# A state loop laid out as 4 state groups by 32 channels instead of 128 channels

## The edit

The 128 partitions of a step now hold 4 groups of 4 states (Q) by 32 channels (DL). A sequence still has 32 steps of 128x1024 elements: 4 chunks, 2 pairs of states, 4 sets of 32 channels. GpSimd computes delta and delta*u for all four chunks in one go (`input_chunks`), both go to DRAM (`store_chunk`) and come back spread over the state groups (`spread_chunk`, two buffers each); B and C are spread to 32 partitions per state group. TensorE sums once per four steps: eight matmuls with the 128x32 weights `stack`, each into one of four groups of 32 output columns. `prod` has eight buffers, A_log is loaded by four transfers, and the slots of the woven work are set anew.

```diff
+    Q, DL = 4, 32
+    NG = N // Q
...
-        prod = sb("prod", [P, 2, 2, L])
+        stack = sb("stack", [P, DL])
+        yg = sb("yg", [P, 2, TT, D])
...
-        PAIRS = N // 2
-        STEPS = C * PAIRS
+        PAIRS = NG // 2
+        GROUPS = C * PAIRS
+        STEPS = GROUPS * Q
         DBU = 4
+        PRODS = 2 * Q
         with ExitStack() as own:
             def sb1(name, shape, dt=FP32):
                 return own.enter_context(nc.sbuf_tensor(name, shape, dt))
...
-            delta = sb1("delta", [P, 2, C, L])
+            delta = sb1("delta", [P, C, L])
             du = sb1("du", [P, C, L])
+            delta_rep = sb1("delta_rep", [P, 2, Q, L])
+            du_rep = sb1("du_rep", [P, 2, Q, L])
+            prod = sb1("prod", [P, PRODS, 2, L])
             xd_row = sb1("xd_row", [2 * N + RMAX, L])
-            rows_bc = sb1("rows_bc", [P, N, 2, L])
+            rows_bc = sb1("rows_bc", [P, NG, 2, L])
             dbu = sb1("dbu", [P, DBU, 2, L])
...
+        chunks = nc.dram_tensor("chunk_scratch", [2, C, 2, P, L], FP32, kind="Internal").ap()
...
-        PE_AT = dict(out=(1, 2, 3, 4), T=(5, 7), X=(8, 8, 10, 11), xdbl=16, dt=(18, 18, 19, 19), Z=(23, 24, 25, 26))
-        ACT_AT = dict(xT=(7, 9), u_init=(10, 11, 13, 14), norm=18, u=17, xdbl=19, delta=21, z=(27, 28, 29, 30), zs=31)
-        DVE_AT = dict(gate=0, res=(4, 6), stats=7, conv=(10, 11, 13, 14))
-        POOL_AT = dict(norm=16, delta=27)
+        PE_AT = dict(out=(1, 1, 2, 2), T=(4, 6), X=(6, 6, 8, 9), xdbl=12, dt=(14, 14, 15, 15), Z=(19, 20, 21, 22))
+        ACT_AT = dict(xT=(6, 8), u_init=(8, 9, 11, 12), norm=21, u=14, xdbl=16, delta=17, z=(23, 24, 25, 26), zs=27)
+        DVE_AT = dict(gate=1, res=(4, 6), stats=14, conv=(8, 9, 10, 12))
+        POOL_AT = dict(norm=18, delta=23)
...
-                    (a_log[:, :, :], hbm[p + "A_log"].rearrange("(c p) n -> p c n", p=P)),
...
+                a = hbm[p + "A_log"].rearrange("(m p) (q n) -> q p m n", p=DL, q=Q)
+                for q in range(Q):
+                    sp.dma_start(a_log[DL * q:DL * (q + 1), :, :, :].rearrange("p c i n -> p (c i) n"),
+                                 a[q]).then_inc(w_loaded, 16)
 
...
             def spread_state_rows(g, j):
 
-                src = xdbl[g % 2:g % 2 + 1, 4 * j * L:4 * (j + 1) * L]
-                sp.dma_start(rows_bc[:, 2 * j:2 * j + 2, :, :].rearrange("p n t l -> p (n t l)"),
-                             src.broadcast_to([P, 4 * L])).then_inc(bc_loaded[j], 16)
+                for q in range(Q):
+                    row = 2 * (NG * q + 2 * j) * L
+                    sp.dma_start(rows_bc[DL * q:DL * (q + 1), 2 * j:2 * j + 2, :, :].rearrange("p n t l -> p (n t l)"),
+                                 xdbl[g % 2:g % 2 + 1, row:row + 4 * L].broadcast_to([DL, 4 * L])
+                                 ).then_inc(bc_loaded[j], 16)
+
+            def store_chunk(g, c):
+
+                sp.wait_ge(du_ready, C * g + c + 1)
+                for k, t in enumerate((delta, du)):
+                    sp.dma_start(chunks[g % 2, c, k, :, :], t[:, c, :]).then_inc(dd_stored[c], 16)
+
+            def spread_chunk(g, c):
+
+                sp.wait_ge(dd_stored[c], 32 * (g + 1))
+                last = STEPS * g + 2 * PAIRS * Q * (c // 2) + PAIRS * Q * (c % 2 - 1) if c >= 2 else \
+                    STEPS * (g - 1) + PAIRS * Q * (c + 3)
+                ge(sp, dA_ready, last)
+                ge(sp, dbu_made, last)
+                for k, t in enumerate((delta_rep, du_rep)):
+                    for q in range(Q):
+                        sp.dma_start(t[DL * q:DL * (q + 1), c % 2, :, :],
+                                     chunks[g % 2, c, k, :, :].rearrange("(i p) l -> p i l", p=DL)
+                                     ).then_inc(rep_loaded[c % 2], 16)
+
+            def batch_inputs(g, first):
+
+                store_state_rows(g)
+                for c in range(C):
+                    store_chunk(g, c)
+                spread_chunk(g, 0)
+                for j in range(PAIRS):
+                    if not first:
+                        sp.wait_ge(prod_made, STEPS * g - (PAIRS - j - 1) * Q)
+                    spread_state_rows(g, j)
+                    if j == 0:
+                        spread_chunk(g, 1)
+                spread_chunk(g, 2)
+                spread_chunk(g, 3)
 
             def state_rows(lay):
                 for b in range(B):
-                    g = lay * B + b
-                    store_state_rows(g)
-                    for j in range(PAIRS):
-                        if b:
-                            sp.wait_ge(prod_made, STEPS * g - PAIRS + j + 1)
-                        spread_state_rows(g, j)
+                    batch_inputs(lay * B + b, b == 0)
 
...
+            for q in range(1, Q):
+                pool.wait_ge(stack_made, q - 1) if q > 1 else None
+                nc.gpsimd.tensor_tensor(out=stack[:, :], in0=stack[:, :] if q > 1 else ident[:, 0:DL],
+                                        in1=ident[:, DL * q:DL * (q + 1)], op=ALU.add).then_inc(stack_made, 1)
 
...
-            def add_tail(g):
+            def input_chunks(g):
 
                 pool.wait_ge(ln_ready, g + 1)
+                pool.wait_ge(u_ready, g + 1)
                 for c in range(C):
-                    nc.gpsimd.tensor_tensor(out=half(delta, g)[:, c, :], in0=half(delta, g)[:, c, :],
-                                            in1=half(yz, g)[:, c, :], op=ALU.add).then_inc(delta_ready, 1)
-
-            def chunk_du(g, c):
-
-                pool.wait_ge(delta_ready, C * g + c + 1)
-                pool.wait_ge(u_ready, g + 1)
-                ge(pool, dbu_made, STEPS * (g - 1) + PAIRS * (c + 1))
-                nc.gpsimd.tensor_tensor(out=du[:, c, :], in0=half(delta, g)[:, c, :], in1=half(u, g)[:, c, :],
-                                        op=ALU.mult).then_inc(du_ready, 1)
-                pool.wait_ge(du_ready, C * g + c + 1)
+                    ge(pool, dd_stored[c], 32 * g)
+                    nc.gpsimd.tensor_tensor(out=delta[:, c, :], in0=delta[:, c, :], in1=half(yz, g)[:, c, :],
+                                            op=ALU.add).then_inc(delta_ready, 1)
+                    pool.wait_ge(delta_ready, C * g + c + 1)
+                    nc.gpsimd.tensor_tensor(out=du[:, c, :], in0=delta[:, c, :], in1=half(u, g)[:, c, :],
+                                            op=ALU.mult).then_inc(du_ready, 1)
 
             def input_terms(g, s):
 
-                c, j = divmod(s, PAIRS)
+                c, j, i = s // (PAIRS * Q), s // Q % PAIRS, s % Q
                 if c == 0:
-                    pool.wait_ge(bc_loaded[j], 16 * (g + 1))
+                    pool.wait_ge(bc_loaded[j], 16 * Q * (g + 1))
+                pool.wait_ge(rep_loaded[c % 2], 32 * Q * ((C * g + c) // 2 + 1))
                 ge(pool, scan_done, STEPS * g + s - DBU + 1)
-                nc.gpsimd.tensor_tensor(out=dbu[:, s % DBU, :, :], in0=du[:, c:c + 1, :].broadcast_to([P, 2, L]),
+                nc.gpsimd.tensor_tensor(out=dbu[:, s % DBU, :, :],
+                                        in0=du_rep[:, c % 2, i:i + 1, :].broadcast_to([P, 2, L]),
                                         in1=rows_bc[:, 2 * j:2 * j + 2, 0, :], op=ALU.mult).then_inc(dbu_made, 1)
 
             def mamba(lay):
-                add_tail(lay * B)
+                input_chunks(lay * B)
                 for b in range(B):
                     g = b + lay * B
                     for s in range(STEPS):
                         if b and s == POOL_AT["norm"]:
                             norm_power(g - 1 + lay * B, True)
                         if b < B - 1 and s == POOL_AT["delta"]:
-                            add_tail(g + 1)
-                        if s % PAIRS == 0:
-                            chunk_du(g, s // PAIRS)
+                            input_chunks(g + 1)
                         input_terms(g, s)
...
             def decays(g, s):
 
-                c, j = divmod(s, PAIRS)
-                if j == 0:
-                    act.wait_ge(delta_ready, C * g + c + 1)
+                c, j, q = s // (PAIRS * Q), s // Q % PAIRS, s % Q
+                act.wait_ge(rep_loaded[c % 2], 32 * Q * ((C * g + c) // 2 + 1))
                 ge(act, prod_made, STEPS * g + s - 1)
                 nc.scalar.activation(ring[:, s % 2, 1, 0:1], zero_col[:, :], ACT.Copy)
                 for i in range(2):
-                    a = nc.scalar.activation(ring[:, s % 2, i, i:L], half(delta, g)[:, c, i:L], ACT.Exp,
-                                             scale=a_neg[:, c, 2 * j + i:2 * j + i + 1])
+                    a = nc.scalar.activation(ring[:, s % 2, i, i:L], delta_rep[:, c % 2, q, i:L], ACT.Exp,
+                                             scale=a_neg[:, c, q, 2 * j + i:2 * j + i + 1])
                 a.then_inc(dA_ready, 1)
 
...
-            def state_sum(g, s):
-
-                c, j = divmod(s, PAIRS)
-                pe.wait_ge(prod_made, STEPS * g + s + 1)
```

(79 more changed lines are left out.)

## What the kernel has to compute

```python
x_dbl = jnp.einsum('bld,rd->blr', ut, x_proj_w)        # dt_low, B_var, C_var
delta = jax.nn.softplus(jnp.einsum('blr,dr->bld', dt_low, dt_proj_w) + dt_proj_b)
A = -jnp.exp(A_log)
dA = jnp.exp(delta[..., None] * A)
dBu = delta[..., None] * B_var[:, :, None, :] * ut[..., None]

def step(h, inp):
    da, dbu, c = inp
    h = da * h + dbu
    y = jnp.einsum('bdn,bn->bd', h, c)
    return (h, y)
_, ys = jax.lax.scan(step, h0, (jnp.moveaxis(dA, 1, 0), jnp.moveaxis(dBu, 1, 0), jnp.moveaxis(C_var, 1, 0)))
y = jnp.moveaxis(ys, 0, 1) + ut * D_param
out_z = y * jax.nn.silu(z)
return jnp.einsum('bld,ed->ble', out_z, out_proj_w)
```

## Where the time went without the edit

| | before |
|---|---|
| measured, median of 3 | 2953.61 us |
| profiled execution, its own time | 2953.89 us |
| its span | 2952.1 us |
| VectorE busy | 2151.1 us (73%) |
| TensorE busy | 2220.4 us (75%), of that 1077.6 us at L862, the sum over states |
| GpSimd busy | 1604.0 us (54%) |
| ScalarE busy | 1328.8 us (45%) |
| granted TensorE clock, mean | 0.91 |
| rows of B and C spread (`rows_bc`) | 128 transfers of 1024 KB, median 4.7 us to landing |

### Its profile

The page is one execution under the profiler, slowest core; times in us unless marked ns, Lnnn a source line. Parts: engine busy times, 40 slices in busy tenths (PEclk is TensorE's granted clock), DMA queues, the critical chain, the costliest instruction groups (busy, mean ns, idle before and its releaser), DMA issues.

```text
span 2952.1 us, 21200 instructions
## 1 busy us (share of the span) xinstructions
PE 2220.4 (75%) x6232; PEld 1148.7 (39%) x6232; DVE 2151.1 (73%) x1791; ACT 1328.8 (45%) x2392; POOL 1604.0 (54%) x893
## 2 busy tenths in 40 slices
PE   4876777777777756499995577777776777767998
PEld 1332323232332326388882223233332323223665
DVE  3988989898988993100025889898988989896222
ACT  4555454646455441122233454646555454643221
POOL 3665766666665761783004766666665766663000
PEclk7998999999998996699997789889999999899999
DMA  7020302203030304586643211303030312201000
GB/s 277 1 114 1 114 30 86 87 29 115 1 114 1 114 0 140 205 303 219 197 155 105 102 65 51 114 1 115 1 114 2 114 39 76 97 19 54 36 36 22
DMA packets 99455, 255.72 MB, mean 87 GB/s; under 512 B 17041, under 2 KB 68625, under 8 KB 80674
## 3 DMA queue, kind: packets, MB, share of 16 engines
q1 hardware_dynamic: 93122, 227.37, 21.7%
q0 software_dynamic: 6240, 27.27, 2.5%
HBM read 222.63 MB, written 23.59 MB: 83 GB/s over the span
## 4 chain that ended last, share of the span: by engine, by line
PE 39%; DVE 36%; issue 13%; ACT 8%; POOL 2%; DMA 1%; DVEq 0%; PEld 0%; SPq 0%; POOLq 0%; PEldq 0%; ACTq 0%
DVE ring L1098 25%; PE y L862 11%; PE pj L981 5%; DVE prod L1108 5%; PE pj L1060 4%; DVE u L1088 3%; PE ring L968 3%; PE y L968 3%; PE y L860 2%; ACT ring L629 2%; PE ring L1047 2%; PE y L1047 2%; PE pj L836 2%; PE pj L818 2%; PE pj L827 1%
## 5 line engine op out<-in xcount | busy, mean ns | idle before, releaser
L460 POOL TENSOR_TENSOR dbu<-du,rows_bc 128x1024 f32<-128x1024 f32 x512 | 1205.0, 2358 | 704.0 <-DVE ring L1098 698.9
L862 PE MATMUL y<-prod,ident 128*128 128x512 f32 x2048 | 1077.6, 656 | 463.1 <-DVE prod L1108 461.9
L1098 DVE TENSOR_TENSOR_SCAN ring<-ring,dbu 128x1024 f32<-128x1024 f32 x512 | 1171.4, 2288 | 152.0 <-ACT ring L629 116.5
L862 PEld LDWEIGHTS y<-prod,ident 128*128 128x128 f32 x2048 | 387.7, 203 | 1082.4 <-DVE prod L1108 706.1
L629 ACT ACTIVATE ring<-delta,a_neg 128x512 f32<-128x512 f32 (+1 forms) x1024 | 657.7, 673 | 0.6
L1108 DVE TENSOR_TENSOR prod<-ring,rows_bc 128x1024 f32<-128x1024 f32 x512 | 626.6, 1224 | 20.5 <-PE y L862 3.0
L627 ACT ACTIVATE ring<-zero_col 128x1 f32<-128x1 f32 x512 | 87.1, 170 | 881.2 <-DVE prod L1108 864.4
L1263 DVE TENSOR_TENSOR yt<-pj,b 128x512 f32<-128x512 f32 x23 | 15.9, 692 | 330.6 <-PE pj L981 330.6
L860 PE MATMUL y<-u,skip 128*128 128x512 f32 x128 | 81.3, 721 | 132.7 <-DVE prod L1108 132.7
L981 PE MATMUL pj<-w,hid 128*128 128x256 f32 x736 | 162.7, 379 | 0.0
L430 POOL TENSOR_SCALAR ve<-mv 128x4 f32<-128x4 f32 x32 | 7.4, 231 | 277.4 <-DVE mv L1134 276.3
(11 more groups left out here) (147 smaller groups left out, 2167.3 us busy)
## 6 DMA issues: line engine op xcount, KB each, us to landing
rows_bc<-xdbl_scratch SPq DMA_DIRECT2D x128, 1024.0 KB, 4.7
w<-in_W SPq DMA_DIRECT2D x46, 1024.0 KB, 5.7
bf_w<-in_up_w POOLq DMA_DIRECT2D x7, 1024.0 KB, 6.5
bf_w<-in_down_w POOLq DMA_DIRECT2D x7, 1024.0 KB, 7.0
x_sorted<-zero_row SPq DMA_DIRECT2D x1, 5888.0 KB, 28.7
xg<-x_sorted SPq DMA_DIRECT2D x23, 256.0 KB, 5.8
y_sorted<-yt SPq DMA_DIRECT2D x23, 256.0 KB, 5.9
g_rows<-x SPq DMA_DIRECT2D x8, 512.0 KB, 3.0
```

Source lines behind the costliest of these rows:

```text
L460: nc.gpsimd.tensor_tensor(out=dbu[:, s % DBU, :, :], in0=du[:, c:c + 1, :].broadcast_to([P, 2, L]), in1=rows_bc[:, 2 * j:2 * j + 2, 0, :], ...
L862: m = nc.tensor.matmul(y[:, c % 2, :], ident[:, :], prod[:, s % 2, i, :], start=False, stop=(j == PAIRS - 1 and i == 1))
L1098: nc.vector.tensor_tensor_scan(out=h, data0=h, data1=flat(dbu[:, s % DBU, :, :]), initial=0.0, op0=ALU.mult, op1=ALU.add).then_inc(scan_do ...
```

## A guess before measuring

The prediction took VectorE to bound the kernel where the change acts. It summed 2953.6 - 9 (TensorE waits) - 5 (slots) + 32 (starts) + 3 (A_log) + 10 (loops) to about 2985 us, range 2958 to 3035 us.

## On the chip

Run time went up by 1.5%.

The kernel after takes 2997.34 us (median of 4 runs, 2994.93 to 3002.87) against 2952.53 us for the kernel before on the same chip: 1.0153 times as long, 95% interval 1.0130 to 1.0175. The profiled execution spans 2993.2 us against 2952.1 us, 41.1 us more.

What follows compares the result with a forecast made beforehand.

Steps and rivals of the forecast that it cites:

- VectorE bounds the loop: Where the change acts: a step costs VectorE a 2288 ns scan and a 1224 ns product, and 512 of each stay.
- Less TensorE work brings at most 9 us: Loop: VectorE waited for TensorE's sums only 3.0 us ahead of products and 6.2 us ahead of gates.
- The new slots bring 5 us: Ahead of scans: ScalarE's softplus bursts, behind 116.5 us of idle time, stay but sit beside other VectorE work; gain 5 us.
- The starts cost 32 us: Ahead of each Mamba block's first scan, where nothing hides it: about 16 us more per block, 32 us for both.
- GpSimd's chain: Block start: four adds and four products in a chain, about 10 us instead of about 6 us.
- the issue of twelve transfers: Block start: eight transfers for the first chunk and four for the rows, 0.48 us each, about 6 us.
- the last store: Block start: storing the last chunk after GpSimd's chain takes about 1.5 to 3 us.
- the landing: Block start: the last transfer lands some 3 to 5 us after the issue, ahead of the first input term.
- Finer loads of A_log cost 3 us: Kernel start: loading A_log in finer pieces costs some 3 us more.
- 10 us inside the loops from GpSimd's burst, the reloads and the lower clock: Loop: burst and reloads fit the four steps `dbu` is ahead; lower TensorE clock lengthens ScalarE's waits; 10 us together.
- gains of 14 us and costs of 10 us: Loop terms: gains of 9 us from TensorE's sums and 5 us from new slots, against 10 us of costs.
- The strongest way to the other side: New slots remove half of ScalarE's 116.5 us of waits, starts cost only 25 us: about 2920 us; chance of faster 0.08.

## Review

### Why the prediction was right

**The main cause.** The kernel became 44.8 us slower (1.0153, interval 1.0130 to 1.0175) because each Mamba block now starts some 21 us later: from GpSimd's first add of delta to the first scan it takes 30.4 and 29.8 us in place of 8.7 and 8.9 us, 42.7 us for both, and nothing hides that time. When the first chunk did not wait for its way through DRAM and the rows of B and C were sent first, with all else of the change kept, the kernel took 2971.5 us, 1.0053 of before. When that chunk was only spread earlier and the rows were sent first, it took 2983.1 us, 1.0091 of before. The ends of the blocks add 8.2 us, of which about 6 us is TensorE's lower granted clock.

- **VectorE bounds the loop.** Right. The scan and the product kept their 2287 and 1224 ns, and the two loops took 1050.0 and 1050.4 us after 1051.7 and 1049.9 us.
- **Less TensorE work brings at most 9 us.** About 5 us of waits went: the 3.0 us ahead of the products, and 2 us at gates inside the loops. But the last gate of each block waits 3.77 us in place of 2.08 us, and the loops together are only 1.2 us shorter. The forecast put the cost of a lower clock inside the loops and none here. Inside the loop the new sum takes 1.92 us at a granted clock of 1.00, but behind the last product TensorE had been idle for 9.1 us, its granted clock was 0.50 in place of the 1.00 of before, and the sum took 3.64 us. The old kernel with three quarters of its sum left out took 2959.7 us, 1.0019 of before.
- **The new slots bring 5 us.** VectorE's wait for ScalarE did not shrink: it went from 116.5 to 120.1 us. Fourteen waits of about 0.4 us went, and each block got 5.6 or 4.5 us and 1.15 us near its start. Whether the lower clock took back a gain of the slots, no run separates.
- **The starts cost 32 us.** The mechanism was right and the size too small: 42.7 us. GpSimd's chain was as forecast (10.3 us), and so was the issue of twelve transfers (5.7 us); the last store held the queue for 0.9 us and not 1.5 to 3 us. The step that missed is the landing, taken as 3 to 5 us behind the last issue. The rows of B and C, issued behind chunk 0's eight transfers, let GpSimd go only at 77.94 us, 11.2 us behind the end of their issue at 66.78 us. The queues were full: transfers onto 32 partitions ran at about 220 GB/s, whether in pieces of 2 KB (218 GB/s) or 8 KB (228 GB/s), where the old rows on 128 partitions ran at 396 GB/s. The Trainium skill, SBUF — State Buffer, section "Door 1: The DMA port swizzle", says that 32 partitions reach only 8 of SBUF's 16 DMA ports, and gives about 218 GB/s for them against 436 GB/s; the traces agree with the first figure and come near the second.
- **Finer loads of A_log cost 3 us.** They cost 0.5 us: `a_neg` was made at 11.94 us in place of 11.40 us.
- **10 us inside the loops from GpSimd's burst, the reloads and the lower clock.** None of it shows: the clock fell from 0.93 to 0.70 in the loops, and they did not grow. The kernel before with its sum cut had 0.67 there and took 4.9 us longer in all (0.09 to 0.28%), its loops 1.4 and 3.2 us.
- **Not in the sum:** the ends of the blocks, +8.2 us. There TensorE is on the path. Its last sum is slow by 1.7 us in each block, the loads of the last layer wait for that sum and no longer for the product (another 2.0 us), and the first matmuls of the last layer ran at a granted clock of 0.59 in place of 1.00, 2.8 us. In the kernel that kept four copies of each chunk in DRAM these matmuls ran at 1.00 although their loads came as late, and the time behind the last product was 255.6 us in place of 258.4 us, which bears out the 2.8 us.

Against the forecast of 31 us more, the starts cost 10.7 us more. The loops became 1.2 us shorter, where gains of 14 us and costs of 10 us were to leave 4 us: 2.8 us more. The ends cost 8.2 us more. GpSimd's first add came 1.4 us earlier, not 3 us later: 4.4 us less. That makes 48.3 us. The measured 44.8 us is 3.5 us less, since the stretch of the experts was 7.2 us shorter in the profiled execution, while the timed difference lies 3.7 us above that of the spans; this part stays open. Errors of both signs cancelled in part, and that the total came within 12 us of the forecast is in part luck. The strongest way to the other side, half of ScalarE's waits gone, did not happen.

### What to carry to other kernels

Work taken off an engine that does not set the pace is worth nothing there, and it can cost something where that engine is on the path, at the ends of a stage: this kernel paid about 6 us for a lower granted clock behind its loops and nothing inside them. What the new layout needs ahead of its first step is paid in full at every start, however well the later ones are hidden. Look at the first pass of a loop by itself: count operations, issue and landing in series, send what is ready first, and don't queue the last needed transfer behind others. Here transfers were fastest where they wrote all 128 partitions and had a long outermost dimension, but a store that grows to allow this can cost more than it gives: with four copies of each chunk in DRAM the spread took 8.8 us in place of 11.8 us and the kernel 3103.2 us.

### What the runs showed of the hardware

- Transfers onto 32 partitions at a time ran at 218 to 244 GB/s with the queues 96% busy or more, in pieces of 2 KB and of 8 KB. Onto 128 partitions they ran at 328 GB/s in pieces of 2 KB (queues 99% busy) and at 396 GB/s in pieces of 8 KB (96%).
- Transfers whose outermost dimension was 4 used a quarter of the DMA engines' time (0.24) and ran at 73 to 89 GB/s. The Trainium skill, DMA: Bandwidth & Descriptors, section "Why a DMA increments its semaphore by 16 and not by 1", says that the number of engines is taken from the slowest dimension of the access patterns, at most 16; by that rule these ran on four, and the traces agree.
- Four matmuls with 128x32 weights into separate column groups run at the same time: the sum of four steps, eight matmuls, took 1.92 us (at 515.11 us in the trace of after), where one step of the old kernel, two matmuls with 128x128 weights, took 1.88 to 1.98 us.
- A granted clock that fell from 0.93 to 0.70 over 2100 us cost no time that shows where TensorE was not the pacing engine. Where it was, the same sum took 3.64 us at 0.50 (1.2 GHz, after 9.1 us of idle time) and 1.92 us at 1.00 (2.4 GHz).
